# The check of the gathered weight maxima moved ahead of the row sums of the last tile pair on VectorE

## The chip, the core and the metric

The kernel runs on one core of one Trainium2 chip. The metric is the device time of one execution in microseconds (us). The median of three runs before the change is 481.93 us (479.68 to 481.97).

## The reference

One gated block with cross-attention and a quantised feed-forward part, for 4 batches of 512 rows of 512 columns, in float32. Cut to what is computed:

```
x = x + tanh(g_xattn) * attention(layernorm(x), ctx)      # 16 heads, 64 context rows per batch
x = x + tanh(g_ffn)   * ffn(layernorm(x))

attention:  q_big  = (h @ Wq.T per head) @ w_kc_q
            kv     = ctx * cos + rotate_half(ctx) * sin
            scores = (q_big @ W_qr) . (kv @ W_kr)
            out    = (softmax(scores) @ kv @ w_kc_kv.T) @ Wo.T
ffn:        _qlinear(x, wq, s) = x @ ((wq - 128) * s).T    # wq are integers, 1408 hidden columns
            out    = _qlinear(silu(_qlinear(x, wq_gate)) * _qlinear(x, wq_up), wq_down)
```

## The kernel before

The 2048 rows are 16 tiles of 128 rows (`NT` is 16, `TPB` is 4 tiles per batch). A first stage folds the projections into two matrices for each batch, G (scores from the normalised rows) and V (output from the probabilities). Then come 16 periods of attention, and then the feed-forward part in two duos of 8 tiles each. Each of the five engines has its own instruction stream, written out by hand; semaphores order them.

**Attention.** In period i TensorE computes the scores of tile i (L1565 for the first, L1573) and the attention of tile i - 3 (L1588), 24 matmuls of 128x512 each. The attention of a tile waits for its transposed probabilities and, for tile t, for `x1_ready` at t; that semaphore starts at 1 and rises with each residual, so tile 14 waits for the residual of tile 12. VectorE takes the row maxima (L1225), subtracts them (L1230), and after ScalarE's exponentials sums the rows and inverts (L1239 to L1245). GpSimd scales the probabilities (L698) and makes the second fp16 part (L692); SyncE's DMA queue transposes them (L547). `residual` on VectorE (L1251, then the statistics L1256 and L1259) adds the attention of a tile to x.

**The last four periods** also prepare the first duo of the feed-forward part. For pair n of its tiles ScalarE normalises rows (L886), VectorE forms four sums and differences of them, `sums_of_duo_rows` (L1295 to L1300), ScalarE makes the first fp16 parts (L966, L972), GpSimd the second ones (L710), and SyncE transposes both (L559). The feed-forward part is a Strassen-like scheme: seven products of 4 matmuls (L1608) for each of 11 column blocks, a *round*, and then the down projection (L1637). The sums of weight blocks that it needs are made by GpSimd (L718) and VectorE (L1356, counted by `s4_step`).

**The weights' maxima.** The integer weights are loaded in 18 pieces; VectorE takes the maximum of each piece in each partition, and `weight_maxima` (L1269 to L1273, period 13) reduces them. SyncE gathers the 128 partitions' values into one (L582, `max_gathered`). `weight_flag` takes the maxima over them (L1278, `max_known`), compares them with a limit and writes one integer, `big` (L1282 to L1284, `big_ready`). Two streams wait for the result. TensorE reads `big` ahead of the attention of tile 14 and takes one of two feed-forward programs by it; with these inputs the one with seven products. SyncE, after it has issued the transpositions of tile 14's probabilities and of the third pair's rows, waits for `max_known`, sends the maxima back to all partitions (L595) and only then issues the transposition of tile 15's probabilities (L547) and of the fourth pair's rows (L559). ScalarE copies the returned maxima (L993), and VectorE computes scale factors from them (L1334 to L1352).

The lines around TensorE's wait:

```
pe.wait_ge(big_ready, 1)
general = pe.value_load(big[0:1, 0:1], min_val=0, max_val=1)
attention_of(NT - 2, 2, B - 1)
attention_of(NT - 1, 3, B - 1)
```

Of the kernel before, what the change touches and what calls it, by code (L numbers as in the profile page):

```python
# [25 lines left out]
NT = B * TPB  # L26
# [56 lines left out]
def gated_block(nc, x_d, ctx_d, ctx_swapped_d, cos_d, sin_d, gx_d, gf_d, wq_d, wkcq_d, wkckv_d,  # L83
                wqr_d, wkr_d, wo_d, wffn_d, sg_d, su_d, sd_d, out_d):
    ctx = ExitStack()
    with ctx:
# [956 lines left out]
        def _(dve):  # L1043
# [30 lines left out]
            def step(instruction):  # L1074

                instruction.then_inc(sc_step, 1)
                steps[0] += 1
                dve.wait_ge(sc_step, steps[0])
# [93 lines left out]
            def x_statistics(t):  # L1172

                nc.vector.bn_stats(x_stats[:, t % TPB, :], x_tile(t)).then_inc(stats_ready, 1)
                hold()
                dve.wait_ge(stats_ready, t + 1)
                nc.vector.bn_aggr(meanvar[:, X, t, :], x_stats[:, t % TPB, :]).then_inc(meanvar_ready, 1)
# [40 lines left out]
            def attention_scores(i):  # L1218

                m = i % 2  # L1220
                if i == 0:
                    first_tile()
                    return
                dve.wait_ge(scores_ready, i + 1)
                nc.vector.tensor_reduce(row_max[:, m, :], by_head(scores_ps(i)), AX.X, ALU.max) \  # L1225
                    .then_inc(row_max_ready, 1)
                dve.wait_ge(row_max_ready, i + 1)
                if i >= 2:
                    dve.wait_ge(p_lo_ready, i - 1)
                nc.vector.tensor_tensor(by_head(ex[m]), by_head(scores_ps(i)),  # L1230
                                        row_max[:, m, :].unsqueeze(2).to_broadcast([P, H, L]),
                                        ALU.subtract).then_inc(shifted_ready, 1)

            def attention_sums(i):
                if i == 0:
                    return
                m = i % 2
                dve.wait_ge(exp_ready, i + 1)
                nc.vector.tensor_reduce(row_sum[:, m, :], by_head(ex[m]), AX.X, ALU.add) \  # L1239
                    .then_inc(row_sum_ready, 1)  # L1240
                dve.wait_ge(row_sum_ready, i + 1)
                nc.vector.tensor_scalar(row_sum[:, m, :], row_sum[:, m, :], 1.0 / P_SCALE, None, ALU.mult) \
                    .then_inc(row_scaled, 1)
                dve.wait_ge(row_scaled, i + 1)
                nc.vector.reciprocal(row_inv[:, m, :], row_sum[:, m, :]).then_inc(row_inv_ready, 1)  # L1245

            def residual(t):


                dve.wait_ge(attn_ready, t + 1)  # L1250
                nc.vector.scalar_tensor_tensor(out=x_tile(t), in0=out_ps(t), scalar=s1("attn_gain"),  # L1251
                                               in1=x_tile(t), op0=ALU.mult, op1=ALU.add) \
                    .then_inc(x1_ready, 1)
                hold()
                dve.wait_ge(x1_ready, t + 2)
                nc.vector.bn_stats(x1_stats[:, t % TPB, :], x_tile(t)).then_inc(x1_stats_ready, 1)  # L1256
                hold()
                dve.wait_ge(x1_stats_ready, t + 1)
                nc.vector.bn_aggr(meanvar[:, X1, t, :], x1_stats[:, t % TPB, :]).then_inc(x1_meanvar_ready, 1)  # L1259

            def maximum_of_piece(n):
                r = n % PPW
                dve.wait_ge(piece_loaded[r % 2], 16 * (n // 2 + 1))
                nc.vector.tensor_reduce(ffn_max[:, n:n + 1], staged(r), AX.X, ALU.max,
                                        apply_absolute_value=True).then_inc(piece_maxed, 1)

            def weight_maxima():

                step(nc.vector.tensor_tensor(sgsu[:, :], sg[:, :], su[:, :], ALU.mult))  # L1269
                nc.vector.tensor_reduce(tens_max[:, 7:8], sgsu[:, :], AX.X, ALU.max,  # L1270
                                        apply_absolute_value=True).then_inc(tensor_max, 1)
                dve.wait_ge(piece_maxed, PIECES)
                nc.vector.tensor_reduce(tens_max[:, 4:7], ffn_max[:, :].rearrange("p (m n) -> p m n", m=3),  # L1273
                                        AX.X, ALU.max).then_inc(tensor_max, 1)

            def weight_flag():
                dve.wait_ge(max_gathered, 16)
                nc.vector.tensor_reduce(worst, gathered[0:1, :].rearrange("a (p k) -> a k p", k=4), AX.X, ALU.max) \  # L1278
                    .then_inc(max_known, 1)
                dve.wait_ge(max_known, 1)  # L1280
                exceeds, any_exceeds = all_max[0:1, 0:3], all_max[0:1, 3:4]
                step(nc.vector.tensor_scalar(exceeds, worst[:, 0:3], EXACT / 4 - ZERO_POINT, None, ALU.is_gt))  # L1282
                step(nc.vector.tensor_reduce(any_exceeds, exceeds, AX.X, ALU.max))
                nc.vector.tensor_copy(big[0:1, :], any_exceeds).then_inc(big_ready, 1)  # L1284
# [18 lines left out]
            for i in range(NT):  # L1303
                attention_scores(i)
                if i > LAG:
                    residual(i - LAG - 1)
                attention_sums(i)
                if i == 0:
                    dve.wait_ge(x_loaded[1], 16)
                elif i == 4:  # L1310
                    for g in range(2, B):
                        dve.wait_ge(x_loaded[g], 16)
                for t in statistics_of_period.get(i, ()):
                    x_statistics(t)
                for n in PIECES_OF_PERIOD.get(i, ()):
                    maximum_of_piece(n)
                if i == NT - LAG:
                    weight_maxima()
                if i == 10:
                    dve.wait_ge(piece_cast, 2 * PPW)  # L1320
                    for out, in0, in1 in segments(s1_of, a21, a22)[4:]:
                        nc.vector.tensor_tensor(out, in0, in1, ALU.add).then_inc(s1_rest, 1)
                elif i == 11:
                    dve.wait_ge(weight_sums, S1_POOL)
                    for out, in0, in1 in segments(s2_of, s1_of, a11)[0:2]:
                        nc.vector.tensor_tensor(out, in0, in1, ALU.subtract).then_inc(s2_begun, 1)
                if i >= NT - TPB:
                    sums_of_duo_rows(i - (NT - TPB))

            residual(NT - 4)  # L1330
            weight_flag()
            residual(NT - 3)
            dve.wait_ge(maxima_copied, 1)
            step(nc.vector.tensor_scalar(w_big, maxima_ps[:, 0:3], EXACT / 4 - ZERO_POINT, None, ALU.is_gt))  # L1334
# [82 lines left out]
            i = TPB - 1  # L1417
# [374 lines left out]
```

## Time and profile before

| | |
|---|---|
| median of three runs | 481.93 us (479.68, 481.93, 481.97) |
| profiled execution | 479.62 us |
| its span, first to last instruction | 477.8 us |
| busy in the span: TensorE matmul | 460.6 us, 96% |
| VectorE | 331.4 us, 69% |
| ScalarE | 262.5 us, 55% |
| GpSimd | 254.0 us, 53% |
| mean granted TensorE clock | 0.992 |

The profile is of one execution; all times in rows count from the first instruction. The span leaves out 1.8 us at its ends. A share of busy time is a mean over stages with different limits; which engine holds up which is to be read from the stage in question. Matmuls overlap in the pipeline and their ends are modelled. The end of an idle stretch is put down to the semaphore event nearest to it, which can name the wrong one where several things end close together.

### The profile page before, as it was taken

What the parts mean: (1) busy time and instruction counts of PE and PEld (TensorE: products, weight loads), DVE (VectorE), ACT (ScalarE), POOL (GpSimd) and SP (SyncE); (2) the same over time, 40 slices, a digit from 0 to 9 for tenths busy, and PEclk for the clock granted to TensorE, in tenths of its full rate; (3) what the DMA queues carried; (4) which work ended last, traced back from release to release, by engine and by line L of the source; (5) the groups of instructions that cost most, each with busy time, mean ns of one, the idle gap of its engine ahead of it and who ended that gap; (6) DMA issues with size and microseconds to landing.
All of it is one profiled execution on the core that took longest, in us unless ns stands there. A gap on an engine that the chain in (4) does not pass through costs nothing.

```text
span 477.8 us, 6437 instructions
## 1 busy us (share of the span) xinstructions
PE 460.6 (96%) x2202; PEld 224.2 (47%) x2202; DVE 331.4 (69%) x505; ACT 262.5 (55%) x351; POOL 254.0 (53%) x276
## 2 busy tenths in 40 slices
PE   8979999989999999999988999999999999999997
PEld 5725278634444444444433444444444444444444
DVE  1656699683698877888878677777534677776232
ACT  2575977634538456458563566666651666675000
POOL 0000003256776656887996389977453577776000
PEclk9999999999999999999998999999999999999999
DMA  8995032662668776467777000000577000000111
GB/s 272 419 373 218 0 91 88 207 161 51 133 148 166 181 210 132 110 170 167 147 152 137 3 0 1 1 1 1 121 161 181 23 1 1 1 1 1 66 44 67
DMA packets 89903, 52.65 MB, mean 110 GB/s; under 512 B 81552, under 2 KB 82064, under 8 KB 88464
## 3 DMA queue, kind: packets, MB, share of 16 engines
q1 hardware_dynamic: 89584, 52.10, 41.2%
q8 instruction: 17, 0.28, 0.2%
q10 hardware_dynamic: 288, 0.16, 0.1%
q14 instruction: 14, 0.11, 0.1%
HBM read 28.13 MB, written 4.19 MB: 68 GB/s over the span
## 4 chain that ended last, share of the span: by engine, by line
PE 77%; ACT 8%; DMA 5%; DVE 3%; POOL 3%; issue 2%; SPq 2%; ACTq 0%; DVEq 0%; POOLq 0%
PE psum L1608 28%; PE psum L1637 16%; PE psum L1588 14%; PE psum L1573 12%; PE psum L1535 4%; DMA v_region<-in_wo 4%; ACT g_region L842 2%; PE psum L1485 2%; ACT v_region L864 1%; ACT work L886 1%; ACT g_region L902 1%; DMA v_region<-x_rows 1%; ACT x_parts L897 1%; PE psum L1565 1%; PE psum L1461 1%
## 5 line engine op out<-in xcount | busy, mean ns | idle before, releaser
L1608 PE MATMUL psum<-v_region,g_region 128*128 128x512 f16 x544 | 123.3, 379 | 0.8 <-issue 0.8
L1588 PE MATMUL psum<-v_region,work 128*128 (+1 forms) x384 | 86.8, 384 | 3.6 <-DVE x_res L1251 3.6
L1608 PEld LDWEIGHTS psum<-v_region,g_region 128*128 128x128 f16 x544 | 53.1, 98 | 65.2 <-issue 1.3
L1573 PE MATMUL psum<-g_region,work 128*128 (+1 forms) x360 | 80.2, 379 | 2.7 <-DVE row_inv L1245 1.9
L1588 PEld LDWEIGHTS psum<-v_region,work 128*128 128x128 f16 x384 | 37.8, 99 | 50.4 <-issue 6.2
L1573 PEld LDWEIGHTS psum<-g_region,work 128*128 128x128 f16 x360 | 35.1, 98 | 45.9 <-issue 2.8
L1637 PE MATMUL psum<-g_region,v_region 128*128 128x512 f16 (+1 forms) x246 | 56.2, 360 | 0.0
L692 POOL TENSOR_TENSOR spare<-work,spare 128x1024 f16<-128x1024 f32 x16 | 34.1, 2132 | 16.2 <-ACT spare L916 16.1
L1404 DVE TENSOR_TENSOR psum<-psum,down_row 128x512 f32<-128x512 f32 x15 | 10.5, 699 | 39.5 <-PE psum L1637 39.5
L813 POOL TENSOR_TENSOR work<-work 128x512 f32<-128x512 f32 x22 | 28.0, 1274 | 15.0 <-ACT work L1014 15.0
L916 ACT ACTIVATE spare<-work 128x1024 f16<-128x1024 f32 x16 | 16.9, 1056 | 34.3 <-POOL work L698 31.0
L1637 PEld LDWEIGHTS psum<-g_region,v_region 128*128 128x128 f16 x246 | 24.1, 98 | 24.5
L1637 PE MATMUL psum<-g_region 128*128 128x512 f16 x128 | 35.5, 379 | 0.0
L1485 PE MATMUL psum<-v_region,work 128*64 128x512 f32 x128 | 30.4, 625 | 4.2 <-DVE v_region L1122 3.5
L686 POOL TENSOR_TENSOR x_parts<-work,x_parts 128x512 f16<-128x512 f32 x16 | 18.5, 1158 | 27.4 <-ACT x_parts L897 27.4
L648 POOL PARTITION_ALL_REDUCE all_max<-tens_max x3 | 1.1, 369 | 59.5 <-DVE tens_max L1083 37.6
L698 POOL TENSOR_TENSOR work<-work,row_inv 128x1024 f32<-128x1024 f32 x15 | 28.6, 1907 | 0.0
L818 POOL TENSOR_TENSOR work<-work 128x512 f32<-128x512 f32 x22 | 28.0, 1273 | 1.1 <-DVE work L1393 1.1
L886 ACT ACTIVATE work<-x_res,ln_bias,ln_scale 128x512 f32<-128x512 f32 (+1 forms) x32 | 23.2, 747 | 9.8 <-POOL ln_bias L681 9.8
L1535 PE MATMUL psum<-work,x_res 128*128 128x256 f32 x128 | 28.1, 380 | 0.3 <-DVE v_region L1122 0.3
L927 ACT ACTIVATE work<-work,sc 128x1024 f32<-128x1024 f32 x15 | 17.1, 1142 | 20.6 <-DVE work L1230 20.6
L1030 ACT ACTIVATE psum<-work,sg 128x512 f32<-128x512 f32 x22 | 15.2, 692 | 22.0 <-DVE work L1396 22.0
(151 smaller groups left out, 781.2 us busy)
## 6 DMA issues: line engine op xcount, KB each, us to landing
work<-in_wffn SPq DMA_DIRECT2D x15, 512.0 KB, 4.5
x_res<-in_wq SPq DMA_DIRECT2D x4, 1024.0 KB, 16.5
out<-spare SPq DMA_DIRECT2D x15, 256.0 KB, 2.1
g_region<-in_wkcq SPq DMA_DIRECT2D x4, 768.0 KB, 15.6
v_region<-in_wo SPq DMA_DIRECT2D x3, 1024.0 KB, 14.5
x_res<-in_x SPq DMA_DIRECT2D x3, 1024.0 KB, 5.1
g_region<-in_wqr SPq DMA_DIRECT2D x4, 384.0 KB, 14.3
g_region<-in_wkckv SPq DMA_DIRECT2D x1, 1024.0 KB, 6.7
```

The source lines that it names most:

```text
L686: nc.gpsimd.tensor_tensor(x_rows[m][:, D:2 * D], xn[m], x_rows[m][:, 0:D], ALU.subtract) \
L692: nc.gpsimd.tensor_tensor(p_rows[m][:, HL:2 * HL], ex[m], p_rows[m][:, 0:HL], ALU.subtract) \
L698: nc.gpsimd.tensor_tensor(by_head(ex[m]), by_head(ex[m]), row_inv[:, m, :].unsqueeze(2).to_broadcast([P, H, L]), ALU.mult) \
L813: nc.gpsimd.tensor_tensor(gate2_sb, gate2_sb, u2_sb, ALU.add).then_inc(gate2_begun, 1)
L818: nc.gpsimd.tensor_tensor(hid_sb[1][n % 2], hid_sb[1][n % 2], u3_sb, ALU.add).then_inc(up2_ready, 1)
L886: return nc.scalar.activation(dst, x_tile(t)[:, d0:d1], ACT.Identity, scale=ln_scale[:, bass.ds(t, 1)], bias=ln_bias[:, bass.ds(t, 1)])
L1485: last = nc.tensor.matmul(slot_of("v", v)[half:half + L, m * D:(m + 1) * D], u_t[:, at_u:at_u + L], wo[:, h, :], start=True, stop=True)
L1535: last = nc.tensor.matmul(slot_of("g", h)[:, c * BL:(c + 1) * BL], wq[:, h, c * P:(c + 1) * P], t2[:, t2_at(h) * BL:(t2_at(h) + 1) * BL], ...
L1573: last = nc.tensor.matmul(scores_ps(k)[:, n * 512:(n + 1) * 512], xt[:, m, sx, c, :], g_at(sy, c, b, n), start=c == 0 and sx + sy == 0, st ...
L1588: last = nc.tensor.matmul(out_ps(k), pt[:, m, sx, q, :], v_at(q, sy, b), start=q == 0 and sx + sy == 0, stop=q == PAIRS - 1 and sx == 1)
L1608: last = nc.tensor.matmul(ps, blocks(w, c), operand(o, sx, c), start=begin and c == 0 and (sx, w) == terms[0], stop=end and c == 1 and (sx ...
L1637: done = nc.tensor.matmul((last_ps(n) if halves == 2 else down_ps(i)) [:, n * width:(n + 1) * width], h_part(d, sx, j)[:, i % TPB * P:(i % ...
```

## The change

`weight_flag()` is called in period 15, after `attention_sums` and ahead of the `sums_of_duo_rows` of the fourth pair, and no longer behind the residual of tile 12 (`residual(NT - 4)`).

```
                 if i == 10: ...
                 elif i == 11: ...
+                if i == NT - 1:
+                    weight_flag()
                 if i >= NT - TPB:
                     sums_of_duo_rows(i - (NT - TPB))

             residual(NT - 4)
-            weight_flag()
             residual(NT - 3)
             dve.wait_ge(maxima_copied, 1)
```

VectorE's stream before, from behind the reciprocal of tile 15 (L1245). The names in brackets are semaphores; `x_sums` and `x_stats` are the kernel's `x2_sums` and `x1_stats`, L1251 stands first for tile 12 and then for tile 13.

```order
L1295 TENSOR_TENSOR x_sums<-psum,work 128x256 [waits x2_lo_ready,x2_hi_ready,x2_norm_ready]
L1296 TENSOR_TENSOR x_sums<-work,psum 128x256
L1298 TENSOR_TENSOR x_sums<-x_sums,psum 128x256 [waits t_step]
L1300 TENSOR_TENSOR x_sums<-psum,x_sums 128x256 [waits t_step]
L1251 SCALAR_TENSOR_TENSOR x_res<-psum,sc,x_res 128x512 [waits attn_ready]
L1256 BN_STATS x_stats<-x_res 128x6 [waits x1_ready,params_loaded]
L1259 BN_AGGR meanvar<-x_stats 128x2 [waits x1_stats_ready,params_loaded]
L1278 TENSOR_REDUCE part_max<-gathered 1x4 [waits max_gathered]
L1282 TENSOR_SCALAR all_max<-part_max 1x3 [waits max_known]
L1283 TENSOR_REDUCE all_max<-all_max 1x1 [waits sc_step]
L1284 CAST big<-all_max 1x1 [waits sc_step]
L1251 SCALAR_TENSOR_TENSOR x_res<-psum,sc,x_res 128x512 [waits attn_ready]
```

The four instructions of the flag stand between the residuals of tiles 12 and 13. VectorE's stream after the change, from the same place:

```order
L1278 TENSOR_REDUCE part_max<-gathered 1x4 [waits max_gathered]
L1282 TENSOR_SCALAR all_max<-part_max 1x3 [waits max_known]
L1283 TENSOR_REDUCE all_max<-all_max 1x1 [waits sc_step]
L1284 CAST big<-all_max 1x1 [waits sc_step]
L1295 TENSOR_TENSOR x_sums<-psum,work 128x256 [waits x2_lo_ready,x2_hi_ready,x2_norm_ready]
L1296 TENSOR_TENSOR x_sums<-work,psum 128x256
L1298 TENSOR_TENSOR x_sums<-x_sums,psum 128x256 [waits t_step]
L1300 TENSOR_TENSOR x_sums<-psum,x_sums 128x256 [waits t_step]
L1251 SCALAR_TENSOR_TENSOR x_res<-psum,sc,x_res 128x512 [waits attn_ready]
L1256 BN_STATS x_stats<-x_res 128x6 [waits x1_ready,params_loaded]
L1259 BN_AGGR meanvar<-x_stats 128x2 [waits x1_stats_ready,params_loaded]
L1251 SCALAR_TENSOR_TENSOR x_res<-psum,sc,x_res 128x512 [waits attn_ready]
```

The four moved up by seven instructions; the two residuals are now neighbours. The streams of TensorE, ScalarE, GpSimd and SyncE are the same as before.

## Rows read from the trace of the kernel before

**Rows 1.** Waits of TensorE in the whole span: us in total, times, longest

```profile
PE psum L1588 <- DVE x_res L1251: 3.6, 1, 3.6
...
PE psum L1573 <- DVE row_inv L1245: 1.9, 2, 1.0
...
PE psum L1608 <- issue: 0.8, 1, 0.8
```

**Rows 2.** Timeline of TensorE, 238 to 264: start, us, what, [idle before <- releaser]

```profile
238.11 10.52 PE L1588 MATMUL psum<-v_region,work 128*128 x48
252.21 12.14 PE L1588 MATMUL psum<-v_region,work 128*128 128x512 f16 x48 [3.57 <-DVE x_res L1251]
```

**Rows 3.** Stretches: length, busy of PE, PEld, DVE, ACT, POOL; clock, DMA share, GB/s

```profile
252.21:255.55 3.34, 3.34 (x8) 1.13 (x9) 2.30 (x12) 1.29 (x3) 3.26 (x2) 0.51 0.97 184
255.55:264.18 8.63, 8.63 (x41) 3.90 (x40) 7.25 (x17) 1.17 (x3) 4.83 (x5) 1.00 0.56 101
...
107.50:110.00 2.50, 2.39 (x12) 1.12 (x13) 2.27 (x2) 0.00 (x0) 1.78 (x9) 1.00 0.72 140
```

**Rows 4.** Timeline of VectorE, 244 to 252

```profile
244.26 0.26 DVE L1245 RECIPROCAL row_inv<-psum 128x16 f32<-128x16 f32 x1
246.11 0.42 DVE L1295 TENSOR_TENSOR x_sums<-psum,work 128x256 f32<-128x256 f32 x1 [1.59 <-ACT psum L886]
...
247.70 0.74 DVE L1251 SCALAR_TENSOR_TENSOR x_res<-psum,sc,x_res 128x512 f32<-128x512 f32 x1
...
249.44 1.01 DVE L1278 TENSOR_REDUCE part_max<-gathered 1x4 f32<-1x512 f32 x1
...
251.12 0.73 DVE L1251 SCALAR_TENSOR_TENSOR x_res<-psum,sc,x_res 128x512 f32<-128x512 f32 x1
```

**Rows 5.** TensorE's sequencer (PEldq): ns min/median/max, first and last start in us

```profile
L1726 PEldq TENSOR_LOAD <-big x1: 489/489/489, 251.2 to 251.2; - x1
...
L1588 PEldq FUSED_REGOPS  x16: 46/46/46, 234.4 to 239.0; - x16
```

**Rows 6.** DMA issues, 228 to 230: KB, us from issue to landing

```profile
gathered<-tens_max SPq DMA_DIRECT2D x1, 2.0 KB, 3.1
```

**Rows 7.** Timeline of ScalarE, 250 to 254

```profile
250.90 1.04 ACT L972 ACTIVATE x_rows<-x_sums 128x1024 f16<-128x1024 f32 x1
...
253.36 0.16 ACT L993 ACTIVATE psum<-all_max 128x4 f32<-128x4 f32 x1
```

**Rows 8.** Timeline of SyncE's queue, 245 to 252

```profile
245.60 4.09 SPq L559 DMA_TRANSPOSE v_region<-x_rows  x2
250.47 0.55 SPq L595 DMA_DIRECT2D all_max<-part_max  x1
251.11 2.05 SPq L547 DMA_TRANSPOSE work<-spare  x1
```

**Rows 9.** DMA issues at 243.53, 250.47, 251.11 and 256.0, to landing

```profile
work<-spare SPq DMA_TRANSPOSE x1, 4.4
...
all_max<-part_max SPq DMA_DIRECT2D x1, 2.0 KB, 2.6
...
work<-spare SPq DMA_TRANSPOSE x1, 5.3
...
v_region<-x_rows SPq DMA_TRANSPOSE x1, 5.5
```

**Rows 10.** Timeline of GpSimd, 248 to 256

```profile
248.69 2.12 POOL L692 TENSOR_TENSOR spare<-work,spare 128x1024 f16<-128x1024 f32 x1
252.29 1.64 POOL L710 TENSOR_TENSOR x_rows<-work,x_rows 128x768 f16<-128x768 f32 x1 [1.48 <-DMA v_region<-x_rows]
253.89 2.13 POOL L710 TENSOR_TENSOR x_rows<-x_sums,x_rows 128x1024 f16<-128x1024 f32 x1
```

**Rows 11.** Timeline of VectorE, 261 to 265

```profile
261.12 0.28 DVE L1356 TENSOR_TENSOR sums_rest<-g_region,v_region 128x256 f16<-128x256 f16 x1
...
264.39 0.75 DVE L1251 SCALAR_TENSOR_TENSOR x_res<-psum,sc,x_res 128x512 f32<-128x512 f32 x1 [1.23 <-PE psum L1588]
```

More of the change, by code:

```diff
@@ L1326, in _ @@
                         nc.vector.tensor_tensor(out, in0, in1, ALU.subtract).then_inc(s2_begun, 1)
+                if i == NT - 1:
+                    weight_flag()
                 if i >= NT - TPB:
@@ L1330, in _ @@
             residual(NT - 4)
-            weight_flag()
             residual(NT - 3)
```

## The prediction, made before the changed kernel was run

> **What bounds the kernel now.** By the page's first part TensorE is busy for 96% of the span, so only a stretch where it stands still, or runs at the lower clock, can give time back. The table of waits names the stretches. The reader is to see that the longest wait of TensorE in the program, 3.6 us in front of L1588 [rows 1], lies exactly where the changed instructions are. The timeline of TensorE places it: attention of tiles 12 and 13 is one run of 48 matmuls from 238.11 to 248.63, then nothing for 3.57 us, then attention of tiles 14 and 15 from 252.21 to 264.35 [rows 2], and behind that, from 264.18 (ends are modelled, so the rows overlap a little), the feed-forward part.
>
> Those 48 matmuls took 12.14 us behind the gap and 10.52 us ahead of it, the same work [rows 2]. The table of stretches says why: 8 matmuls took 3.34 us at a granted clock of 0.51, which is the 1.2 GHz level with a slice of the higher one, and the next 40 took 8.63 us at 1.00, the 2.4 GHz level, 0.216 us each [rows 3]. At the higher level the 8 would take 1.73 us. So the stop costs 3.57 us of standing and 1.6 us of slow clock, 5.2 us together.
>
> What ends the stop? The table of waits names the residual of tile 13 (L1251, from 251.12), but I do not believe it: in the code attention of tile 14 waits for x1_ready at 14, which is the residual of tile 12, and for big_ready. VectorE's timeline has the residual of tile 12 at 247.70 to 248.44, its statistics behind it, then the four instructions of the flag from 249.44, over by 251.2 [rows 4]. TensorE's sequencer reads the flag at 251.2 in 0.489 us [rows 5], and the first matmul starts at 252.21. The flag is what is late.
>
> **The change, part by part.** Nothing is added or removed. The four instructions (the first takes 1.01 us; 1.68 us from its start to the start of the instruction behind the four, 249.44 to 251.12 [rows 4]) go in front of the row sums of the fourth pair of tiles. Their input was sent between 228 and 230 and landed 3.1 us later [rows 6], over 10 us before the new place, so the wait that moves with them is met.
>
> *Cost on VectorE.* The last instruction ahead of the new place, the reciprocal of tile 15, starts at 244.26 and takes 0.26 us; the row sums start only at 246.11, after 1.59 us of waiting for ScalarE [rows 4]. The flag then runs from about 244.43 to 246.11. That is the whole hole and no more: 0 to 0.1 us of delay for the row sums. I take nothing. If that cover were gone (ScalarE earlier, or a flag 1.68 us long in front of the sums), the sums would end at 249.4 instead of 247.8, and ScalarE, which takes them up at 250.90 [rows 7], would still not see it; the residual of tile 12 would end at 250.1 and tile 14 start at 250.4, which the step on tile 15 shows to be early enough. The residual of tile 12 stays at 247.70 and that of tile 13 moves from 251.12 to about 249.44.
>
> *First effect: tile 14.* The flag is known at 246.1 instead of 251.2. Next in line is the residual of tile 12, 248.44, and the end of the run of tile 13, 248.63. The load of the flag can lie under the running matmuls: the register instructions of L1588, which belong to the matmuls of tile 12 from 238.11 to about 243.3, are all done at 239.0 [rows 5], so the sequencer is 4 us ahead of the array. Tile 14 then starts at 248.7 and ends at 253.9. If the load had to wait for the array, it would cost the 1.01 us from 251.20 to 252.21 again: start 249.7, end 254.9.
>
> The Trainium skill, page "TensorE: Matmul & The Clock Gate", section on the array's architectural detail, gives TensorE a queue of 64 instructions; tile 13 is 24 matmuls and 24 weight loads, which fit, so by that rule the start is 248.7, and by the row of before with an idle array it is 249.7. The end of the run is the same by both, as the next step shows.
>
> *Second effect: tile 15, and what is late next.* Its probabilities must be transposed by a DMA. SyncE's queue now waits for the flag's first result from 249.69 (245.60 + 4.09), issues the transfer of the maxima at 250.47 and only then the transposition, at 251.11 [rows 8], landing 5.3 us later at 256.4 [rows 9]. With the change the maxima are known at 245.5, while SyncE still issues the two transpositions begun at 245.60 for 4.09 us; the maxima go out at about 249.7, and the transposition of tile 15 is then held by GpSimd's second part of the probabilities, 248.69 + 2.12 = 250.81 [rows 10]. It leaves at 250.9, 0.2 us earlier. Landing: 5.3 us as that very transfer took gives 256.2; 4.4 us as its predecessor took, issued at 243.53 [rows 9], gives 255.3. I take 256.2. Tile 15 is 24 matmuls of 0.216 us, 5.2 us: it ends at 261.4 (or 260.5).
>
> *Third: the feed-forward part* needs the last two transposed rows of the duo. Their second part waits for GpSimd: an instruction from 252.29, released by a landing of transposed rows (1.48 us of wait), and one from 253.89 for 2.13 us [rows 10], so to 256.02. Neither is moved by the change. The transposition leaves at 256.0 and lands 5.5 us later, 261.5 [rows 9]; with the 4.4 us of the fastest, 260.4. So this ends together with tile 15, and the feed-forward part starts at max(261.4, 261.5) + 0.1 = 261.6, in place of 264.18. Bounds: 260.6 with both fast landings.
>
> *The rest of VectorE.* ScalarE copies the maxima at 253.36 [rows 7], behind work that nothing moves. So the factors and the differences of weights stay, to 261.40, the residual of tile 14 stays right behind them, and that of tile 15 moves from 264.39, where it waited for TensorE, to about 263.1 [rows 11]. VectorE's three instructions of a residual take 1.9 us (as 249.44 - 247.70 with the last one's end [rows 4]), so it comes to its first feed-forward addition at about 264.9, when TensorE is 3.3 us into the round of seven products. TensorE needs that addition only in the second round: a round is 28 matmuls of 0.216 us, 6.05 us, and one product more, so it asks at 268.5, 3 us after the addition is done. The sixth product needs the weights' differences of 261.4 and is reached at 266. In the feed-forward part TensorE waits for nothing but 0.8 us of issue at L1608 [rows 1], so what is gained at the start of the feed-forward part stays to the end.
>
> Sum against the profiled execution: 264.18 - 261.6 = 2.6 us. It took 479.62 us (span 477.8), so 477.0. The median of the runs shown is 481.93, 2.3 above it (they reach from 479.68 to 481.97), and I put the sum on the median: **479.3 us**. Of the 5.2 us that the stop cost, half comes back as a second, shorter stop of 256.3 - 253.9 = 2.4 us in front of tile 15.
>
> **Rivals.** *The clock falls in the new stop.* Before, two stops of 1.0 us at L1573 left the clock at 1.00 [rows 1, 3], and the stop of 3.57 us was followed by 0.51 [rows 2, 3]; 2.4 us lies between, nothing in the trace decides it. Price: 1.6 us as above. Tile 15 ends at 263.0, the feed-forward part starts at 263.1, gain 1.1: 480.8 us. A stop of 1.4 us (if the flag's load waits for the array) speaks against it.
>
> *No gain: the flag was not the wait.* If the residual of tile 13 really released TensorE, as the table says, it now ends at 250.2, tile 14 at 255.8, still ahead of the landing at 256.2: the forecast, 479.3. No gain at all would need something else that holds the feed-forward part at 264, and I find none: 481.9.
>
> *Slower: the maxima's transfer gets in the way.* It goes out at 249.7 and not at 250.47, while the second transposition of those issued from 245.60 is still under way: its landing releases GpSimd only at 252.29 [rows 10], and through it the last transposition and the feed-forward part. If the maxima's 2.6 us [rows 9] stood wholly in front of it, the chain ends at 264.2 and the gain is gone; TensorE then stands 2.8 us ahead of the feed-forward part, and if the clock falls there as it did behind 3.57 us, 1.6 us come on top: 483.5 us. It decides from a delay of 1.0 us with the clock's fall, of 2.6 us without. Against it: the transfer is 2 KB, issued behind the transposition.
>
> The Trainium skill, page "DMA: Bandwidth & Descriptors", section "Queues, rings and completion order", says an engine takes its descriptors in the ring's order; by that rule a transfer issued later doesn't hold up the transposition ahead of it, and this case would not happen. The trace of before shows no such overlap, so I keep a small chance.
>
> **Chances.** Forecast with its bounds, gain 2.4 to 3.6 us: 0.62. Clock falls: 0.25. No gain: 0.08. Slower: 0.05. This kernel's runs spread by 2.3 us, so about 0.5% (2.4 us) is what a measurement can tell from no change. The forecast lies just past that, the fast landings well past it: three quarters of its chance I count as faster, a quarter as the same; the clock case is a third faster by the runs' spread, else the same; no gain is the same, the last one slower. Faster 0.55, same 0.40, slower 0.05. Range: 476.0 (3.6 us of gain and a median that falls on the fast side of the spread by the 2.3 us) to 481.4 (the clock case and a little more); the forecast's own is 478.3 to 479.6.
>
> **What would show it.** Right: VectorE's wait of 1.59 us gone and the flag ending at 246.1; tile 14 at 248.7; a stop of TensorE of 1.4 to 2.4 us ending at 255.3 to 256.3, released by the DMA of tile 15; the feed-forward part from 260.6 to 261.7 with the clock at 1.00; an unchanged 213.6 us from there to the end of the span. Wrong: row sums later than 246.3; tile 14 not before 250; the clock at 0.5 behind the new stop; the last transposition landing after 262; TensorE waiting in the second round of the feed-forward part.

## The result, and the profile after

| | before | after |
|---|---|---|
| median of 20 runs each | 480.28 us (477.87 to 481.97) | 477.68 us (475.65 to 479.85) |
| profiled execution | 479.62 us | 477.67 us |
| its span | 477.8 us | 475.9 us |
| mean granted TensorE clock | 0.992 | 0.996 |

The ratio is 0.9949 with an interval of 0.9931 to 0.9966: faster by 0.5%. Here and below the ratio is taken from all runs of the two sets, and it can differ from the quotient of their medians. The medians are 2.6 us apart, the two profiled executions 1.95 us. The profile of after is late by 0.1 us before anything that the change touches (the reciprocal of tile 15 starts at 244.36, at 244.26 in [rows 4]); I take this off where the two traces are compared.

VectorE's timeline of after, from the reciprocal on (start us, duration us, what, idle time before it in brackets):

```profile
244.36 0.26 DVE L1245 RECIPROCAL row_inv<-psum 128x16 f32<-128x16 f32 x1
244.53 0.99 DVE L1278 TENSOR_REDUCE part_max<-gathered 1x4 f32<-1x512 f32 x1
245.56 0.23 DVE L1282 TENSOR_SCALAR all_max<-part_max 1x3 f32<-1x3 f32 x1
...
246.00 0.14 DVE L1284 CAST big<-all_max 1x1 int32<-1x1 f32 x1
246.22 0.42 DVE L1295 TENSOR_TENSOR x_sums<-psum,work 128x256 f32<-128x256 f32 x1
...
249.54 0.72 DVE L1251 SCALAR_TENSOR_TENSOR x_res<-psum,sc,x_res 128x512 f32<-128x512 f32 x1
```

The flag fills the hole of 1.59 us of [rows 4] and the row sums start where they did, 246.11 + 0.1. TensorE's timeline of after:

```profile
238.21 15.81 PE L1589 MATMUL psum<-v_region,work 128*128 x72
255.85 5.35 PE L1589 MATMUL psum<-v_region,work 128*128 128x512 f16 x24 [1.83 <-DMA work<-spare]
262.30 1.46 PE L1609 MATMUL psum<-v_region,g_region 128*128 128x512 f16 x6 [1.09 <-DMA v_region<-x_rows]
```

The run of 48 matmuls has become one of 72: tile 14 follows tile 13 without a gap, and the stop of 3.57 us [rows 2] is gone. In its place stand two short ones, 1.83 us ahead of tile 15 and 1.09 us ahead of the feed-forward part. The three stretches from the first stop on (length, busy of PE, PEld, DVE, ACT, POOL, then granted clock, DMA share, GB/s):

```profile
253.90:255.80 1.90, 0.13 (x1) 0.00 (x0) 1.59 (x10) 0.00 (x0) 1.90 (x2) 1.00 1.02 190
255.85:261.20 5.35, 5.35 (x24) 2.27 (x24) 5.26 (x11) 1.17 (x3) 4.68 (x5) 1.00 0.82 146
261.20:262.30 1.10, 0.01 (x2) 0.03 (x1) 1.01 (x3) 0.00 (x0) 0.00 (x0) 1.00 0.00 0
```

The clock is at 1.00, the 2.4 GHz level, behind the first stop, where [rows 3] had 0.51 behind the long one. The only stretch of after with a lower clock is at 33.3 to 36.4 us (0.50), far ahead of the change; before has one there too.

In the third stretch TensorE, ScalarE, GpSimd and the DMA engines do nothing (DMA share 0.00) for 1.1 us. The timeline puts the stop down to the last transposition, whose landing is signalled at 261.78. That covers the stop up to there and leaves 0.5 us that it can't explain; tile 15 started 0.05 us behind its own landing in experiment 3 (255.51, 255.56). The rest is found by looking at TensorE's sequencer. The one row of the branch into the feed-forward program (ns minimum, median and maximum, then the starts of the first and last in us), in after:

```profile
L1733 PEldq COMPARE_BRANCH  x1: 4842/4842/4842, 257.3 to 257.3; - x1
```

and in before:

```profile
L1732 PEldq COMPARE_BRANCH  x1: 3400/3400/3400, 260.4 to 260.4; - x1
```

In after it lasts from 257.29 to 262.13, 0.35 us beyond the last landing, and the first product starts 0.17 us behind its end. In before it ended at 263.83, under the matmuls of tile 15, which ran to 264.35.

So the balance of the profiled pair: the feed-forward part starts at 262.30 and not at 264.18, 1.88 us earlier, 1.98 us with the 0.1 us of late start. From there to the end of the span it is 213.6 us in both, the span is 1.9 us shorter and the execution 1.95 us.

### The profile page after: what moved, and what is told of

The parts are those of the page before. It is cut to its first block, busy times and chain, and to the rows that moved or that the text cites. A ratio compares the mean times of both kernels' runs of the same rounds, so it can differ in the third digit from the quotient of the medians.

```text
span 475.9 us, 6437 instructions
## 1 busy us (share of the span) xinstructions
PE 459.1 (96%) x2202; PEld 223.6 (47%) x2202; DVE 331.1 (70%) x505; ACT 262.5 (55%) x351; POOL 253.6 (53%) x276
## 4 chain that ended last, share of the span: by engine, by line
PE 77%; ACT 7%; DMA 6%; POOL 3%; SPq 2%; issue 2%; DVE 2%; POOLq 0%; ACTq 0%; DVEq 0%
PE psum L1609 28%; PE psum L1638 16%; PE psum L1574 13%; PE psum L1589 13%; PE psum L1536 4%; DMA v_region<-in_wo 4%; ACT g_region L842 2%; DMA v_region<-x_rows 2%; PE psum L1486 2%; ACT v_region L864 1%; ACT g_region L902 1%; ACT work L886 1%; POOL x_rows L710 1%; ACT x_parts L897 1%; PE psum L1566 1%
## 5 line engine op out<-in xcount | busy, mean ns | idle before, releaser
L1589 PE MATMUL psum<-v_region,work 128*128 (+1 forms) x384 | 85.3, 379 | 1.8 <-DMA work<-spare 1.8
L692 POOL TENSOR_TENSOR spare<-work,spare 128x1024 f16<-128x1024 f32 x16 | 34.1, 2130 | 16.2 <-ACT spare L916 16.1
L698 POOL TENSOR_TENSOR work<-work,row_inv 128x1024 f32<-128x1024 f32 x15 | 28.6, 1905 | 0.0
## 6 DMA issues: line engine op xcount, KB each, us to landing
out<-spare SPq DMA_DIRECT2D x15, 256.0 KB, 2.0
```

The costliest lines, as they stand in the source:

```text
L692: nc.gpsimd.tensor_tensor(p_rows[m][:, HL:2 * HL], ex[m], p_rows[m][:, 0:HL], ALU.subtract) \
L698: nc.gpsimd.tensor_tensor(by_head(ex[m]), by_head(ex[m]), row_inv[:, m, :].unsqueeze(2).to_broadcast([P, H, L]), ALU.mult) \
L1589: last = nc.tensor.matmul(out_ps(k), pt[:, m, sx, q, :], v_at(q, sy, b), start=q == 0 and sx + sy == 0, stop=q == PAIRS - 1 and sx == 1)
```

## The experiments

Theory F: the flag was TensorE's wait, and with it gone the feed-forward part waits for the transpositions. Rival R: the residual of tile 13, which the profile names, was the wait. Rival B, formed on the trace of after: the branch is the last thing ahead of the feed-forward part. The sequencer's rows give starts to 0.1 us; the second decimal of a branch's start and end is worked out from its duration and the windows that it lies in. Where a kernel has filler matmuls, their result is read by nobody.

**1. Before, with the flag read by TensorE behind tile 15.** VectorE's order is that of before.

```
-            pe.wait_ge(big_ready, 1)
-            general = pe.value_load(big[0:1, 0:1], min_val=0, max_val=1)
             attention_of(NT - 2, 2, B - 1)
             attention_of(NT - 1, 3, B - 1)
+            pe.wait_ge(big_ready, 1)
+            general = pe.value_load(big[0:1, 0:1], min_val=0, max_val=1)
```

> The kernel before, with one edit: TensorE waits for the flag and reads it behind the attention of tiles 14 and 15, not ahead of them. VectorE's order is the old one. If the flag was what held TensorE (and not the residual of tile 13), tile 14 starts at about 248.7 us without any move on VectorE, and if the residual of tile 13 was it, at 252. Tile 15 then waits for its transposed probabilities, which SyncE still issues at 251.1 behind the maxima, landing at about 256.4. What then bounds the feed-forward part tells two theories apart. Theory of the prediction (the landing of the last transposed rows, 261.5): feed-forward from about 261.7, span 475.3, 2.5 us less than before. Theory from the changed kernel's trace (the branch into the feed-forward part, 4.8 us there, 3.4 us before, and nothing can start under it): the read and the branch come behind the issue of tile 15, near 258 to 259, so the feed-forward part starts at 262.5 to 263.8, 0.5 to 1.7 us less than before.

Measured: 479.70 us beside 480.18 of before in the same runs, ratio 0.9991 (0.9962 to 1.002): the same. TensorE's timeline:

```profile
238.22 15.80 PE L1588 MATMUL psum<-v_region,work 128*128 x72
256.52 5.35 PE L1588 MATMUL psum<-v_region,work 128*128 128x512 f16 x24 [2.50 <-DMA work<-spare]
263.30 1.46 PE L1608 MATMUL psum<-v_region,g_region 128*128 128x512 f16 x6 [1.42 <-issue]
```

The gap at tile 14 is gone while VectorE still makes the residual of tile 13 behind the flag. So the flag was the wait, and R falls. But most of the gain is spent ahead of the feed-forward part, which starts 0.9 us earlier than in before, too little to be told in the times. Here the trace says "issue" and no longer DMA: the last transposed rows landed at 260.3, three microseconds before the first product.

```profile
L1732 PEldq COMPARE_BRANCH  x1: 3645/3645/3645, 259.5 to 259.5; - x1
```

The branch stands behind the read of the flag, and that now behind tile 15's matmuls, which start at 256.52 only. It ended at 263.1, more than a microsecond behind tile 15 (261.87), and the product came 0.2 us later. Here only B fits.

**2. After, with tile 15's attention inside both arms of the branch,** so that the branch lies under tile 14.

```
             attention_of(NT - 2, 2, B - 1)
-            attention_of(NT - 1, 3, B - 1)
...
+            def last_tile():
+                attention_of(NT - 1, 3, B - 1)
...
             with pe.If(general != 0):
+                last_tile()
...
             with pe.Else():
+                last_tile()
                 feed_forward(seven_products, exact)
```

> The changed kernel, with one edit: the attention of tile 15 stands inside both arms of TensorE's branch, so the branch is issued behind tile 14 and runs while TensorE waits for tile 15's probabilities. If the branch bounds the start of the feed-forward part (262.30 in the changed kernel, with the last transposed rows landed at 261.78 and tile 15 done at 261.1), that start now follows the landing: 261.8 to 261.9, 0.4 to 0.5 us less than the changed kernel, span about 475.4, 0.994 of before. If instead the landing itself needs 0.5 us to be seen by TensorE, the start stays at 262.3 and the span at 475.9. If the branch takes over 5 us from where it now stands (near 250.5), tile 15 starts late, behind 255.9, and the gain shrinks or turns to a loss.

Measured: 480.11 beside 480.18, ratio 0.9989 (0.9971 to 1.0006). The gain of the whole change is gone.

```profile
257.45 7.04 PE L1589 MATMUL psum<-v_region,work 128*128 128x512 f16 x24 [3.63 <-DMA work<-spare]
264.33 1.46 PE L1609 MATMUL psum<-v_region,g_region 128*128 128x512 f16 x6
```

The branch ran from 249.8 for 4.35 us, under the matmuls, as meant, and no gap is left ahead of the feed-forward part. But the transposition of tile 15, issued at 250.88, landed at 257.40, 6.5 us later and not 4.7; the stop grew to 3.63 us, and behind it the clock stood at half. The stretch:

```profile
257.60:261.00 3.40, 3.40 (x9) 1.22 (x8) 3.40 (x4) 0.21 (x1) 3.04 (x3) 0.50 0.88 195
```

A 16 KB transfer of instructions at 251.7, inside the branch's time, lies inside that transposition's time too, and so does another one at 255.0. That they are the reason for the 1.8 us more is what their place suggests and no run shows by itself. In experiment 5 the same transposition took 6.2 us, also with such a transfer inside (256.4), and experiment 3 bears on it from the other side.

**3. After, with the arms exchanged,** so that the program that is taken stands right behind the branch. It was run beside the unedited kernel of after.

```
-            with pe.If(general != 0):
+            with pe.If(general == 0):
+                feed_forward(seven_products, exact)
+            with pe.Else():
...
                 feed_forward(plain_products, split)
-            with pe.Else():
-                feed_forward(seven_products, exact)
```

> The changed kernel itself, unedited, beside the three others of this series. Ratio to before 0.995 as in the first series. Its runs should show one slow-clock stretch (0.996) in most and sometimes a second (0.993), which costs 1.7 us.

> The changed kernel with the two arms of TensorE's branch exchanged: the test is for the flag being zero, the program of seven products stands first and the other one behind it. Same work. Theory: in the changed kernel the feed-forward part starts late because the branch jumps to code far away that must first be fetched (the branch took 4.84 us, to 262.13, with one 16 KB instruction transfer in it). With the wanted arm next in line there is nothing far to fetch: the branch takes well under 1 us, ends near 258, and the start follows the landing of the last transposed rows, at 261.8 to 261.9 if that transfer still takes 5.6 us (0.4 us less than the changed kernel), or near 260.7 if the instruction transfer was also what made it 5.6 and not 4.4 us (1.6 us less; span 474.3). Rival: the branch waits for something else, as for all matmuls ahead of it to be done, and stays at 3.4 to 4.8 us; then nothing changes (span 475.9).

Measured, with before at 480.76: after 478.09, ratio 0.996 (0.9938 to 0.9982); arms exchanged 477.02, ratio 0.9927 (0.9905 to 0.9949). The two intervals overlap, so the 1.1 us between the medians is not settled by the times alone; the traces show its place. In the repeat of after, whose profile is 1.7 us early in this part and has no low clock at 33 us, the branch took 5.74 us (255.51 to 261.25) and the first product came 0.16 us behind it. With the arms exchanged:

```profile
255.56 5.35 PE L1589 MATMUL psum<-v_region,work 128*128 128x512 f16 x24 [1.72 <-DMA work<-spare]
260.75 1.46 PE L1609 MATMUL psum<-v_region,g_region 128*128 128x512 f16 x6
```

```profile
L1733 PEldq COMPARE_BRANCH  x2: 77/1818/3560, 257.0 to 469.1; - x2
```

The branch takes 77 ns (the second one, at 469.1, is the jump over the other arm at the program's end; it took 3.56 us, and experiment 4 comes back to it). The feed-forward part follows tile 15 directly, 1.55 us earlier than in after, of which 0.3 us is tile 15's own earlier start. B holds: in after, the branch was the last thing. But it was so by 0.35 us only. Had the branch alone gone, the landing at 261.78 would have held the start to about 261.8 (an estimate, by the lag of 0.05 us above), 0.5 us earlier; the full gain needed the landing to come earlier as well, and it did.

The DMA part of the page, cut to the time of the branch in after (packets, MB, share of 16 engines; then issues with the time to landing):

```profile
q8 instruction: 1, 0.02, 1.2%
...
v_region<-x_rows SPq DMA_TRANSPOSE x1, 5.6
```

and cut to the time of that same last transposition, 255.9 to 260.0, with the arms exchanged, where no transfer of instructions appears:

```profile
q1 hardware_dynamic: 2803, 0.70, 98.1%
...
v_region<-x_rows SPq DMA_TRANSPOSE x1, 4.0
```

The landing is longer not because the data took longer to move. With the arms exchanged the DMA engines are idle from 259.5, 0.4 us ahead of the landing. In after they are idle from 259.8, 2.0 us ahead of it (DMA share 0.00 in the line below), and the transfer of instructions, at 259.7, is the last thing that they did:

```profile
259.80:261.80 2.00, 1.41 (x7) 0.44 (x5) 2.00 (x6) 0.00 (x0) 0.73 (x1) 1.00 0.00 0
```

The Trainium skill, page "Runtime: NRT & Kernel Launch", section "Instruction fetch mechanics", says that instructions are fetched in 16 KiB blocks in their sequence, and that a taken branch to a place outside what is held must first fetch it by DMA. The traces agree: one transfer of 16 KB within each far branch (3.40, 3.65, 4.35 and 4.84 us), two within the one of 5.74 us, and 0.08 us where the taken arm stands next.

**4. Before, with the arms exchanged.** The same edit as in 3.

> The kernel before with the two arms of TensorE's branch exchanged and VectorE's order as it was. In the kernel before the branch ends at 263.83 us, 0.3 us ahead of the last matmul of tile 15 (to 264.35), so it is hidden and its removal brings nothing: feed-forward part from 264.2, span 477.8, ratio 1.000 within 0.002. The last transposed rows should land 4.1 to 4.4 us after they leave at 256.0, not 5.5, if the instruction transfer of the branch is what delayed them. Rival: the feed-forward part's first matmuls were already held by the branch in some runs; then 0.3 to 0.5 us less than before.

Measured: 480.88 beside 480.36, ratio 1.0013 (0.9992 to 1.0034): nothing, although the branch took 78 ns in place of 3.4 us. In before it was wholly covered by tile 15. So the cost of the branch was brought out by the change, and what experiment 3 gained at the start of the feed-forward part can't be had without it.

The exchange is not free. The far jump now stands at the program's end, with two transfers of instructions, and there the output is written. L637, the last write, in before and here (first and last issue, then the shortest, median and longest time to landing):

```profile
L637 SPq DMA_DIRECT2D out<-spare x2: 332/332/333, 472.9 to 475.3; - x2
DMA to landing us min/median/max: 1.7/1.7/1.7
...
L637 SPq DMA_DIRECT2D out<-spare x2: 333/333/333, 473.4 to 475.7; - x2
DMA to landing us min/median/max: 2.5/3.0/3.5
```

In all eight profiles with the arms as they were it is 1.7 us. With the arms exchanged the last write landed after 1.7 us in experiment 3 and after 3.5, 3.9 and 3.2 us in experiments 4, 8 and 9, which makes those three spans 1.5 to 2.2 us longer at their end. That the jump is the reason is what the eight against the three suggest; no run tried it apart. This profile also stood at half clock for longer than before's 3.4 us:

```profile
249.40:256.20 6.80, 5.51 (x14) 1.91 (x15) 5.60 (x23) 3.65 (x7) 5.49 (x4) 0.50 0.97 177
```

**5. Before, with TensorE kept busy ahead of the flag:** twelve filler matmuls behind tile 13. It prices the clock by itself.

```
+            pe.wait_ge(row_inv_ready, NT)
+            keep_busy(12)
             pe.wait_ge(big_ready, 1)
```

> The kernel before, with 12 extra matmuls of 128x512 whose result nobody reads, on TensorE between the attention of tile 13 and the wait for the flag. They fill 2.6 of the 3.57 us of the stop and take nothing from anybody. If the slow clock behind the stop costs 1.6 us, the granted clock stays at 1.00 through tiles 14 and 15 (10.5 us for their 48 matmuls in place of 12.1), the feed-forward part starts at 262.6 in place of 264.2, and the span is 1.6 us shorter than before: 476.2. If the clock falls for another reason than standing still, or the branch bounds the start, less than that: between 0 and 1.6 us.

Measured: 479.44 beside 480.18, ratio 0.9962 (0.9943 to 0.9981). The quotient of the two medians is 0.9985, outside that interval, so a gain is shown by the times but not its size. This profile is 1.06 us late from tile 12 on.

```profile
253.27 10.56 PE L1588 MATMUL psum<-v_region,work 128*128 128x512 f16 x48 [0.98 <-DVE x_res L1251]
263.92 1.46 PE L1608 MATMUL psum<-v_region,g_region 128*128 128x512 f16 x6
```

```profile
253.30:263.90 10.60, 10.53 (x48) 4.50 (x49) 9.35 (x27) 2.41 (x6) 8.10 (x6) 1.00 0.83 140
```

Tiles 14 and 15 took 10.56 us at clock 1.00, and 12.14 at first 0.51 in [rows 2, 3]: 1.58 us, which is the prediction's 1.6. Less 1.06 the feed-forward part starts at 262.86, 1.3 us earlier than before. The missing 0.3 us fits the branch, which is uncovered here too: it ended at 263.75, and the first product came 0.17 us behind it, as in after. So about two thirds of what the change gained in the profiled pair (1.3 of 1.98 us) is the price of the clock and could be had without moving the flag.

**6. Before, with the flag between the row sums and the residual of tile 12,** one step earlier than before and behind GpSimd's start on tile 15.

```
-            residual(NT - 4)
             weight_flag()
+            residual(NT - 4)
             residual(NT - 3)
```

> The kernel before, with the flag's four instructions one step earlier than there and one later than in the change: between the row sums of the fourth pair and the residual of tile 12. The flag is known at about 249.5 and the residual of tile 12 at 250.2, so tile 14 starts at 250.5 in place of 248.7 in the changed kernel. By the theory that tile 15's landing (255.8 to 256.4), and not tile 14's start, sets what follows, tile 14 ends at 255.7 and all behind it is as in the changed kernel: span 475.9 within 0.4 us, 1.9 us less than before. By the rival that each microsecond at the start of tile 14 counts, the span is 1.8 us longer than the changed kernel's, 477.7.

Measured: 480.25 beside 480.18, ratio 0.9997 (0.9979 to 1.0015). TensorE's stop before tile 14 is 3.96 us long, longer than before. VectorE's and GpSimd's timelines show why:

```profile
248.71 2.04 DVE L1282 TENSOR_SCALAR all_max<-part_max 1x3 f32<-1x3 f32 x1
```

```profile
248.61 2.12 POOL L692 TENSOR_TENSOR spare<-work,spare 128x1024 f16<-128x1024 f32 x1
```

An instruction on three numbers took 2.04 us and ended at 250.75, with GpSimd's of 128x1024, which ended at 250.73. The flag was no earlier than in before, and the residual of tile 12, for which tile 14 also waits, now stood behind it (251.03). That makes the stop longer.

**7. The same, with the result of that instruction in PSUM.**

```
-                exceeds, any_exceeds = all_max[0:1, 0:3], all_max[0:1, 3:4]
+                exceeds, any_exceeds = psum[0:1, 1504:1507], all_max[0:1, 3:4]
```

> The kernel with the flag between the row sums of the fourth pair and the residual of tile 12, which gained nothing because its second instruction (compare three numbers in one partition, L1282) took 2.04 us, from 248.71 to 250.74, ending with GpSimd's L692 at 250.73. One edit: that compare writes its three numbers to PSUM in place of SBUF. Theory: VectorE's compare between two SBUF operands is held while GpSimd's instruction runs; with a PSUM result it is not, takes 0.2 us, the flag is known at 249.4, tile 14 starts at 250.5 and the span is the changed kernel's within 0.4 us (475.9), 2 us less than with the SBUF result (477.9). Rival: the 2 us were the write of one partition beside the running transpositions; then the reduce behind it or the cast, which still write SBUF, take them over and the span stays at 477.9.

Measured: 479.02 beside 480.76, ratio 0.9968 (0.9947 to 0.9988). This profile is 1.28 us late from tile 12 on.

```profile
250.08 0.15 DVE L1282 TENSOR_SCALAR psum<-part_max 1x3 f32<-1x3 f32 x1
```

```profile
249.96 2.13 POOL L692 TENSOR_TENSOR spare<-work,spare 128x1024 f16<-128x1024 f32 x1
```

0.15 us with the same GpSimd instruction under way: the 2.04 us were a wait for something that both share and that a result in PSUM doesn't need. The Trainium skill, page "SBUF — State Buffer", section "Who interferes with whom", says that VectorE in its two-port modes, which a `tensor_scalar` can enter, and GpSimd hold one pair of ports for a whole instruction while the other waits; the pair of 2.04 and 0.15 us agrees. TensorE here:

```profile
252.31 12.21 PE L1588 MATMUL psum<-v_region,work 128*128 128x512 f16 x48 [2.40 <-issue]
264.55 1.46 PE L1608 MATMUL psum<-v_region,g_region 128*128 128x512 f16 x6
```

```profile
253.30:256.70 3.40, 3.40 (x10) 1.18 (x8) 2.24 (x12) 1.45 (x3) 3.07 (x2) 0.50 0.97 181
```

The stop is 1.2 us shorter than before, but behind it the clock fell all the same. In before's time the feed-forward part starts at 263.3, 0.9 us earlier, and not 1.9 us as was expected.

**8. Arms exchanged, with TensorE kept busy in the new stop:** eight filler matmuls between tiles 14 and 15.

```
             attention_of(NT - 2, 2, B - 1)
             pe.wait_ge(row_inv_ready, NT)
+            keep_busy(8)
+            attention_of(NT - 1, 3, B - 1)
```

> The changed kernel with the arms exchanged and, between the attention of tiles 14 and 15, 8 extra matmuls of 128x512 whose result nobody reads: 1.7 us of the new stop, which was 1.83 us in the profiled run. If the new stop makes the clock fall in some runs (3 of 20 runs of the changed kernel had 0.993 in place of 0.996), no run of this one has 0.993, and its median is 0.0 to 0.3 us below that of the arms exchanged alone. If it doesn't, both have the same share of such runs. The extra matmuls could end later than tile 15's landing in some runs and cost up to 0.2 us.

Measured: 477.07 beside 480.76, ratio 0.9933 (0.9912 to 0.9954), and 477.02 without the fillers. No difference: in the typical execution the clock does not fall in the new stop. One of its ten runs still had a mean clock of 0.993, the others 0.995 or more, and of the eleven without the fillers two had less than 0.995 (0.991 and 0.993). So at least one lower clock has another place; whether the stop of 1.8 us sometimes causes one as well stays open.

**9. Arms exchanged, and SyncE issues tile 15's transposition ahead of the maxima.**

```
+            transpose_probabilities(NT - 1)
             sp.wait_ge(max_known, 1)
             sp.dma_start(all_max[:, 4:8], worst.unsqueeze(1).to_broadcast([1, P, 4])).then_inc(max_spread, 16)
-            transpose_probabilities(NT - 1)
```

> The changed kernel with the arms exchanged, and SyncE issues the transposition of tile 15's probabilities ahead of the transfer of the maxima, not behind it. It leaves at 250.84 either way, since GpSimd releases it. If the maxima's transfer, issued 1.2 us ahead of it, slows it, the landing takes 4.4 us, not 4.67, tile 15 starts at 255.2 in place of 255.56 and the span is 0.3 us shorter (474.4). The maxima leave at 252.9 and land at about 255.5 to 256, so ScalarE's copy, at 253.3 now, comes 2.3 us later, and the weights' differences end at 263.6; the sixth product asks for them at 265.0, so nothing waits. If the landing still takes 4.67 us, the maxima are not what slows it, and the span stays. Loss if the differences come later than 265.0.

Measured: 475.82 us (six runs) beside 480.36, ratio 0.9909 (0.9881 to 0.9937): the lowest of all, 0.9% ahead of before. That it is faster than experiment 3 (0.9905 to 0.9949) is not shown, as the two intervals overlap.

```profile
254.89 5.35 PE L1589 MATMUL psum<-v_region,work 128*128 128x512 f16 x24 [1.30 <-DMA work<-spare]
260.30 1.46 PE L1609 MATMUL psum<-v_region,g_region 128*128 128x512 f16 x6
```

Tile 15's transposition was issued at 250.53 and landed 4.3 us later, where it took 4.7 with the maxima sent 1.2 us ahead of it (after, experiments 3, 6, 7 and 8) and 5.2 to 5.3 with 0.64 us (before, experiments 1 and 4). Experiments 2 and 5 are outside this order, 6.5 and 6.2 us, with two transfers of instructions and one inside. The feed-forward part starts 0.45 us earlier than in experiment 3; the span of this profile is 0.8 us longer all the same, as its last write landed 1.5 us later. The later return of the maxima cost nothing that the trace shows: VectorE's differences of weights behind them ended at 261.55, as in after. Of the 5.2 us only this stop ahead of tile 15, 1.30 us, is left.

## Why the prediction was right, and where it was not

The direction and its main steps held. The time did not: 479.3 was forecast and 477.68 measured, outside the forecast's own 478.3 to 479.6 and inside the range of 476.0 to 481.4.

- *The flag was TensorE's wait, not the residual of tile 13:* held, by experiment 1 against the name that the table of waits gives [rows 1].
- *No cost on VectorE:* held, row sums at 246.11 + 0.1. But the 1.68 us were taken as the flag's own length, and experiments 6 and 7 show that they depend on GpSimd: the same four instructions behind the sums take over 3 us. The 0.35 us of L1282 in before ended with L692 too, at 250.83 and 250.81. In the hole L1282 took 0.23 us and ended at 245.79, with GpSimd's L710 at 245.77: it came there just before that instruction's end. So the place in the hole was good by luck, for a reason that the prediction did not have. Its fallback, "a flag 1.68 us long in front of the sums", has no measurement.
- *Tile 14 without a gap, the load of the flag under the running matmuls:* held.
- *Tile 15:* forecast 256.2, with 255.3 as the bound; it was 255.85, or 255.75 less the late start. The transposition took 4.7 us, between the two rows it was bounded by. The maxima's transfer now stands further ahead of it, which is the reason that experiment 9 suggests. The stop was 1.83 us, inside 1.4 to 2.4.
- *The clock stays up:* held in the profile and in most runs. Of after's 20 runs 15 have a mean clock of 0.996 (median 477.67), as the profiled one with its single low stretch at 33 us, 3 have 0.993 (479.56) and 2 have 1.0 (475.71).
- *The last transposed rows:* forecast 261.5 (256.0 + 5.5), measured 261.78 (256.18 + 5.60): 0.18 of the 0.28 us by a later issue, 0.10 by the landing.
- *The start of the feed-forward part:* **this step failed.** It read max(tile 15, last rows) + 0.1 = 261.6, and it was 262.30. The max lacked a third term, the branch, which ended at 262.13. It is the larger part, about 0.4, of the 0.7 us that the profiled gain fell short of 2.6 us; the later landing is the rest. In the trace of before the branch was to be seen, 3.4 us long and 0.5 us from being uncovered; the prediction read TensorE's sequencer for the flag's load [rows 5] but not behind tile 15.
- *213.6 us from there to the end:* held, to 0.1 us.
- *The sum on the median:* the second step that failed, and the larger in the time. It was put on 481.93, the median of three runs; 20 runs of before have 480.28. Subtracting the 2.6 us from that gives 477.7, which would have hit, but partly by luck: the profiled pair gained 1.95. The rest of the medians' 2.6 us goes with the clock. Of the 84 runs of before beside the experiments, 29 with a mean clock of 0.992 have a median of 479.67, near the profiled execution, and 34 with 0.989 one of 481.03; the median of before lies between the two groups. In after most runs are like the profiled one. Where the lower clocks of 0.989 lie was not traced in before: a long stretch at half clock stands at tile 14 in experiment 4 (6.8 us) and at 31 to 38 us, far ahead of the change, in experiment 7. So how much of it the change takes away stays open.

Of the rivals, the fall of the clock in the new stop did not come in the profile. The slower case, the maxima in the way of the second transposition of 245.7, did not come either: GpSimd took up its landing at 252.44, 252.34 less the late start, beside 252.29 [rows 10]. The prediction said that before shows no such overlap; it does, as the maxima went out at 250.47 while the second transposition begun behind 245.60 landed at 252.1. No gain would have come by something that holds the feed-forward part; such a thing was there, but 1.9 us earlier than where it would have eaten the gain.

## What to carry to other kernels

When a long wait goes, look at what lay covered under it on the same engine's sequencer, branches and register loads above all: they stand in no busy time, and the releaser column puts their wait down to the nearest transfer. Put the arm of a branch that is taken next to it, and look at what the jump over the other arm meets where it then stands. Set a small instruction of VectorE where GpSimd is between two of its own, or give it a result in PSUM, and take the baseline from many runs with their clocks, not from three.

## What the runs showed of the hardware that I had not expected

- A taken branch of TensorE to a program far behind it took 3.40 to 5.74 us, and 0.08 us to the next instruction. It was shortest with the DMA engines nearly idle (3.40 us in before) and longest under transpositions (4.84 and, with two transfers of instructions, 5.74 us in after's two profiles).
- The last transposition of rows landed in 4.0 to 4.6 us in the five profiles without an instruction transfer inside its time (experiments 1, 2, 3, 8 and 9), and in 4.2 and 4.4 us in experiments 4 and 5, where one lay in its last 0.6 us. It landed in 4.8 us in experiment 7, with one 1.2 us behind its issue and one near its end. It took 5.5, 5.6 and 5.6 us in before, after and experiment 6, where one came as the data ended, about 2 us ahead of the landing (in before and experiment 6 another one in the last 0.2 us), and 6.5 us in the repeat of after, with two. Exchanging the arms in after takes away both the transfer and the longer landing; that the transfer itself is the cause was not tried apart.
- A `tensor_scalar` on 1x3 numbers lasted 0.23, 0.35 or 2.04 us by what GpSimd was doing, and 0.15 us with a result in PSUM. The product over 128x11 numbers at L1269 shows the same in before: 1.34 us, over at 227.88, beside GpSimd's L698, over at 227.85.
- The length of a stop does not by itself tell whether the clock falls behind it: it fell behind 2.40 us (experiment 7), and stayed at 1.00 behind 2.50 us (experiment 1).
